# An attention and mixture layer on eight cores: the order of the first loads and of the first stage is changed

**Profiler page.** The page is one execution under the profiler, slowest core; times in us unless marked ns, Lnnn a source line. Parts: engine busy times, 40 slices in busy tenths (PEclk is TensorE's granted clock), DMA queues, the critical chain, the costliest instruction groups (busy, mean ns, idle before and its releaser), DMA issues.

```text
span 1098.0 us, 13995 instructions; the slowest of 8 cores (1094.9 to 1098.0 us)
## 1 busy us (share of the span) xinstructions
PE 1036.1 (94%) x4964; PEld 482.4 (44%) x5064; DVE 363.7 (33%) x576; ACT 386.7 (35%) x369; POOL 43.7 (4%) x86
## 2 busy tenths in 40 slices
PE   1488999999999999999999999999999999999998
PEld 1254444444444444444444444444444444444443
DVE  3146325333333433333343333333444421110111
ACT  3257515334433543333354334334555520000000
POOL 2000010000000000000000000000000000000000
PEclk9989999999999999999999999999999999999999
DMA  9955024120201422020242202027200745666621
GB/s 214 226 176 179 14 42 81 33 39 1 39 16 32 69 39 39 1 39 1 39 78 39 39 1 39 1 39 154 39 1 1 116 113 129 151 153 153 134 58 68
DMA packets 21522, 77.53 MB, mean 71 GB/s; under 512 B 2768, under 2 KB 2768, under 8 KB 19408
## 3 DMA queue, kind: packets, MB, share of 16 engines
q0 software_dynamic: 11808, 43.03, 22.9%
q1 hardware_dynamic: 5040, 25.21, 7.1%
q10 hardware_dynamic: 4608, 8.39, 2.1%
HBM read 111.26 MB, written 8.39 MB: 109 GB/s over the span
## 4 chain that ended last, share of the span: by engine, by line
PE 92%; DMA 3%; ACT 2%; issue 1%; DVE 1%; POOL 0%; ACTq 0%; DVEq 0%; POOLq 0%
PE FB L537 20%; PE FB L543 15%; PE FB L540 10%; PE AV L580 10%; PE SC L564 10%; PE SC L629 5%; PE FB L629 5%; PE FB L620 4%; PE FB L493 4%; PE SC L620 4%; DMA v<-ar 3%; PE FB L549 2%; PE SC L475 1%; DVE st_s L281 1%; ACT v L419 1%
## 5 line engine op out<-in xcount | busy, mean ns | idle before, releaser
L451 ACT ACTIVATE p<-SC,cst_s 128x1024 bf16<-128x1024 f32 x256 | 284.5, 1114 | 391.2 <-PE SC L564 350.5
L537 PE MATMUL FB<-xn_s,wk 128*128 128x512 bf16 x1000 | 236.4, 379 | 1.9 <-DVE v L344 0.6
L543 PE MATMUL FB<-wv_s,xn_s 128*128 128x512 bf16 x756 | 178.7, 379 | 0.6
L379 DVE TENSOR_TENSOR sum<-sum,p 128x1024 bf16<-128x1024 bf16 x224 | 154.0, 688 | 41.0 <-ACT p L451 31.2
L580 PE MATMUL AV<-p,v 128*128 128x512 bf16 x502 | 150.1, 379 | 4.3 <-ACT p L451 3.8
L537 PEld LDWEIGHTS FB<-xn_s,wk 128*128 128x128 bf16 x1024 | 100.2, 98 | 121.2 <-issue 0.7
L564 PE MATMUL SC<-q,k 128*128 128x512 bf16 x503 | 150.1, 379 | 1.4 <-DVE q L342 0.9
L540 PE MATMUL FB<-xn_s,wq 128*128 128x512 bf16 x500 | 123.4, 379 | 0.7
L543 PEld LDWEIGHTS FB<-wv_s,xn_s 128*128 128x128 bf16 x768 | 75.1, 98 | 90.6
L340 DVE CAST k<-FB 128x512 bf16<-128x512 f32 x64 | 44.3, 692 | 176.4 <-PE FB L537 176.4
L344 DVE CAST v<-FB 128x512 bf16<-128x512 f32 x48 | 33.2, 692 | 147.2 <-PE FB L543 147.2
(11 more groups left out here) (75 smaller groups left out, 605.8 us busy)
## 6 DMA issues: line engine op xcount, KB each, us to landing
attn_s<-x SPq DMA_DIRECT2D x16, 1024.0 KB, 6.9
wv_s<-wv POOLq DMA_DIRECT2D x16, 512.0 KB, 14.9
wk<-wk POOLq DMA_DIRECT2D x16, 512.0 KB, 6.2
wq<-wq POOLq DMA_DIRECT2D x16, 512.0 KB, 8.2
v<-xr SPq DMA_DIRECT2D x16, 512.0 KB, 4.9
y<-v ACTq DMA_DIRECT2D x32, 256.0 KB, 2.9
wv_s<-wb POOLq DMA_DIRECT2D x10, 512.0 KB, 7.0
wv_s<-wo POOLq DMA_DIRECT2D x6, 512.0 KB, 9.3
```

What stands on the lines that cost most here:

```text
L379: v.tensor_add(sum_s[h % 2], sum_s[h % 2], p_s[n % NP]).then_inc(p_sum, 1)
L451: s.activation(p_s[n % NP], SC[n % 2], AF.Exp, bias=cst_s[:, 2:3], scale=SCALE).then_inc(p_ex, 1)
L537: m = t.matmul(fbank(n), lhsT=wk_s[a % 2][:, c * DH:(c + 1) * DH], rhs=xn(c)[:, b * NB:(b + 1) * NB], start=(c == 0), stop=(c == ND - 1))
L543: m = t.matmul(fbank(n), lhsT=xn(c)[:, b * 128:(b + 1) * 128], rhs=wv_s[:, c * NB:(c + 1) * NB], start=(c == 0), stop=(c == ND - 1))
```

**Starting point.**

| | before |
|---|---|
| median of the runs | 1099.91 us |
| lowest, highest | 1097.81 us, 1170.95 us |
| the profiled execution: its time | 1099.6 us |
| its span on the slowest core, and on all cores | 1098.0 us, 1094.9 to 1098.0 us |
| TensorE busy, share of the span | 1036.1 us, 94% |
| VectorE, ScalarE, GpSimd busy | 363.7 us, 386.7 us, 43.7 us |
| TensorE waits for ScalarE's `center`, up to 170 us | 30.7 us in 8 waits |
| TensorE waits for the weights of A and the router | 15.6 us in 1 wait |

**Task.**

```python
xn = _layernorm(x, axis=-1)            # (x - mean) / sqrt(var + 1e-5)
q = heads(xn @ Wq.T); k = heads(xn @ Wk.T); v = heads(xn @ Wv.T)   # 16 heads of 128
probs = softmax(q @ k.T * 128 ** -0.5, axis=-1)
attn = merge(probs @ v) @ Wo.T

base_out = xn @ W_base.T + b_base
expert_idx = argmax(softmax(xn @ router_W.T))                      # one of 8
h = einsum('bsd,erd->bser', xn, A) * onehot(expert_idx)            # rank 16 each
delta = einsum('bser,eor->bso', h, Bw)
out = x + attn + base_out + delta * 2.0
```

**Patch.** All 16 chunks of x move from SyncE's queue to GpSimd's, and are issued there between the weights: chunk 0, half of V's weights, chunk 1, the other half, chunks 2 and 3, A and the router, chunks 4 to 11, the weights of head 0, chunks 12 to 15, the weights of head 1. The products of A and the router for a chunk are computed beside V of the chunk three later (`LAG`). From chunk 4 on (`EARLY`) the transposes of the next chunk go ahead of V, `center` runs two chunks ahead and `stats` and `rstd` three. VectorE's `shift` is taken out of `stats`, and one more activation with `Ln` stands ahead of ScalarE's loop.

```diff
@@ -26,6 +26,8 @@
 EPS = 1e-5
 NP = 4
 NX = 4
+LAG = 3
+EARLY = 4
 JE = 3
 JORDER = list(range(JE, ND)) + list(range(JE))
 PRE, POST = 10, 22
@@ -204,12 +206,7 @@
 
         @block.sync
         def _(e):
-            for tc in range(NT):
-                if tc == 1:
-                    e.dma_start(out=eye_s, in_=eye_d).then_inc(ld_eye, 16)
-                if tc >= NX:
-                    e.wait_ge(xt_ok, tc - NX + 1)
-                e.dma_start(out=xst[tc % NX], in_=x_d[tc * 128:(tc + 1) * 128, :]).then_inc(ld_x[tc % NX], 16)
+            e.dma_start(out=eye_s, in_=eye_d).then_inc(ld_eye, 16)
             e.dma_start(out=bb_s, in_=bb_d).then_inc(ld_bb, 16)
             e.dma_start(out=first_s, in_=first_d).then_inc(ld_first, 16)
             for j in range(ND):
@@ -227,19 +224,32 @@
                 e.dma_start(out=wk_s[h % 2], in_=wk_d[h * 128:(h + 1) * 128, :]).then_inc(ld_wk[h % 2], 16)
                 e.dma_start(out=wq_s[h % 2], in_=wq_d[h * 128:(h + 1) * 128, :]).then_inc(ld_wq[h % 2], 16)
 
-            def load_v(g):
-                for q in range(4):
+            def load_v(g, lo=0, hi=4):
+                for q in range(lo, hi):
                     e.dma_start(out=wv_s[:, q * W:(q + 1) * W],
                                 in_=wv_d[(4 * g + q) * 128:(4 * g + q + 1) * 128, :]).then_inc(ld_wv[q], 16)
+
+            def load_x(lo, hi):
+                for tc in range(lo, hi):
+                    if tc >= NX:
+                        e.wait_ge(xt_ok, tc - NX + 1)
+                    e.dma_start(out=xst[tc % NX], in_=x_d[tc * 128:(tc + 1) * 128, :]).then_inc(ld_x[tc % NX], 16)
 
             def load_t(i):
                 kind, j = tiles[i]
                 src = wb_d if kind == "b" else wo_d
                 e.dma_start(out=wt_s[i % 8], in_=src[j * 128:(j + 1) * 128, :]).then_inc(ld_wt[i % 8], 16)
 
-            load_v(0)
+
+            load_x(0, 1)
+            load_v(0, 0, 2)
+            load_x(1, 2)
+            load_v(0, 2, 4)
+            load_x(2, 4)
             e.dma_start(out=arw_s, in_=ar_d).then_inc(ld_ar, 16)
+            load_x(4, 12)
             load_kq(0)
+            load_x(12, NT)
             load_kq(1)
             e.dma_start(out=bw_s, in_=bw_d).then_inc(ld_bw, 16)
             for h in range(2, H):
@@ -272,6 +282,7 @@
             v.memset(cst_s[:, 0:1], EPS).then_inc(cst_ok, 1)
             v.memset(cst_s[:, 1:2], 0.0).then_inc(cst_ok, 1)
             v.memset(cst_s[:, 2:3], SHIFT).then_inc(cst_ok, 1)
+            v.memset(cst_s[:, 3:4], 1.0).then_inc(cst_ok, 1)
             v.memset(ones_s, 1.0).then_inc(cst_ok, 1)
 
             def stats(tc):
@@ -281,8 +292,10 @@
                     v.bn_stats(st[:, q * 6:(q + 1) * 6], xst[tc % NX][:, q * NB:(q + 1) * NB]).then_inc(bn_ok, 1)
                 v.wait_ge(bn_ok, 4 * (tc + 1))
                 v.bn_aggr(mv_s[:, 2 * tc:2 * tc + 2], st).then_inc(mv_ok, 1)
+
+            def shift(tc):
+                v.wait_ge(mv_ok, tc + 1)
                 v.wait_ge(rs_ok, tc + 1)
-                v.wait_ge(mv_ok, tc + 1)
                 v.scalar_tensor_tensor(nr_s[:, tc:tc + 1], mv_s[:, 2 * tc:2 * tc + 1], -1.0,
                                        rs_s[:, 2 * tc + 1:2 * tc + 2], ALU.mult, ALU.mult).then_inc(nr_ok, 1)
 
@@ -296,13 +309,26 @@
                 v.tensor_copy(ar_s[:, tc * AW:(tc + 1) * AW],
                               AV[:, (tc % 2) * NB:(tc % 2) * NB + AW]).then_inc(ar_ev, 1)
 
-            for tc in range(NT + 2):
-                if tc < NT:
-                    stats(tc)
-                if 1 <= tc <= NT:
-                    xn_half(tc - 1)
-                if 2 <= tc < NTC + 2:
-                    ar_copy(tc - 2)
+            for tc in range(3):
+                stats(tc)
+                shift(tc)
+                if tc < 2:
+                    xn_half(tc)
+            for tc in range(2, EARLY + 1):
+                stats(tc + 1)
+                xn_half(tc)
+                shift(tc + 1)
+            stats(EARLY + 2)
+            shift(EARLY + 2)
+            for tc in range(EARLY, NT + LAG):
+                if tc + 3 < NT:
+                    stats(tc + 3)
+                if tc + 1 < NT:
+                    xn_half(tc + 1)
+                if tc + 3 < NT:
+                    shift(tc + 3)
+                if tc - LAG - 1 < NTC:
+                    ar_copy(tc - LAG - 1)
 
 
             ar3 = ar_s.rearrange("p (t w) -> p t w", t=NTC)
@@ -397,7 +423,10 @@
 
         @block.scalar
         def _(s):
-            s.wait_ge(cst_ok, 4)
+            s.wait_ge(cst_ok, 5)
+
+
+            s.activation(rc_s[:, 0:4], cst_s, AF.Ln, bias=cst_s[:, 3:4], scale=0.0)
 
             def rstd(tc):
                 s.wait_ge(mv_ok, tc + 1)
@@ -423,15 +452,24 @@
                 s.wait_ge(v_mm, tc + 1)
                 s.copy(v_s[0][:, tc * NB:(tc + 1) * NB], fbank(tc)).then_inc(v_ev, 1)
 
-            for tc in range(NT + 2):
-                if tc < NT:
-                    rstd(tc)
-                if 1 <= tc <= NT:
-                    xn_half(tc - 1)
-                if tc < NT:
-                    center(tc)
-                if tc >= 2:
-                    v_copy(tc - 2)
+            for tc in range(EARLY + 1):
+                rstd(tc)
+                center(tc)
+                if tc >= 1:
+                    v_copy(tc - 1)
+                xn_half(tc)
+            rstd(EARLY + 1)
+            center(EARLY + 1)
+            rstd(EARLY + 2)
+            for tc in range(EARLY, NT + 1):
+                if tc + 2 < NT:
+                    center(tc + 2)
+                if tc + 1 < NT:
+                    xn_half(tc + 1)
+                if tc + 3 < NT:
+                    rstd(tc + 3)
+                if tc > EARLY:
+                    v_copy(tc - 1)
 
             def reciprocal(h):
                 s.wait_ge(sum_mm, h + 1)
@@ -477,11 +515,15 @@
                     m.then_inc(tr_mm, 1)
 
             def v_first(tc):
-                own = tc < NTC
+                own = tc - LAG
+                along = 0 <= own < NTC
                 if tc >= 2:
                     t.wait_ge(v_ev, tc - 1)
-                    if own:
-                        t.wait_ge(ar_ev, tc - 1)
+                if along:
+                    if own == 0:
+                        t.wait_ge(ld_ar, 16)
+                    if own >= 2:
+                        t.wait_ge(ar_ev, own - 1)
                 for c in range(ND):
                     if c == 0:
                         t.wait_ge(xa_ok, tc + 1)
@@ -489,24 +531,26 @@
                         t.wait_ge(xb_ok, tc + 1)
                     if tc == 0 and c % 4 == 0:
                         t.wait_ge(ld_wv[c // 4], 16)
-                    lhs = xn(c)[:, tc * 128:(tc + 1) * 128]
-                    m = t.matmul(fbank(tc), lhsT=lhs, rhs=wv_s[:, c * NB:(c + 1) * NB], start=(c == 0), stop=(c == ND - 1))
+                    m = t.matmul(fbank(tc), lhsT=xn(c)[:, tc * 128:(tc + 1) * 128],
+                                 rhs=wv_s[:, c * NB:(c + 1) * NB], start=(c == 0), stop=(c == ND - 1))
                     if c == ND - 1:
                         m.then_inc(v_mm, 1)
-                    if own:
-                        if tc == 0 and c == 0:
-                            t.wait_ge(ld_ar, 16)
-                        m = t.matmul(AV[:, (tc % 2) * NB:(tc % 2) * NB + AW], lhsT=lhs,
+                    if along:
+                        m = t.matmul(AV[:, (own % 2) * NB:(own % 2) * NB + AW],
+                                     lhsT=xn(c)[:, own * 128:(own + 1) * 128],
                                      rhs=arw_s[:, c * AW:(c + 1) * AW], start=(c == 0), stop=(c == ND - 1))
                         if c == ND - 1:
                             m.then_inc(ar_mm, 1)
 
             t.wait_ge(ld_eye, 16)
-            for tc in range(NT + 1):
-                if tc < NT:
-                    transposes(tc)
-                if tc >= 1:
-                    v_first(tc - 1)
+            for tc in range(EARLY):
+                transposes(tc)
+                v_first(tc)
+            transposes(EARLY)
+            for tc in range(EARLY, NT):
+                if tc + 1 < NT:
+                    transposes(tc + 1)
+                v_first(tc)
 
             def fill(h, lo, hi):
 
```

**Forecast.** Transfers were to bound the lead-in until V of chunk 4 at about 45 us, then TensorE: 60 us, plus 3 to 4 us for the clock, put K at 109 us, 24 us sooner. Forecast 1075 us, range 1064 to 1086.

**After the run.** New time over old: 0.984, so faster.

| | before | after |
|---|---|---|
| median of the runs | 1098.93 us | 1081.14 us |
| lowest | 1097.81 us | 1080.81 us |
| ratio after to before, 95% interval | | 0.984 (0.9821 to 0.9859) |
| span of the profiled execution | 1098.0 us | 1079.5 us |
| first K product | 133.09 us | 114.40 us |

The kernel became 1.6% faster. The highest run of each kernel, 1170.95 us before and 1299.27 us after (one die at a clock of 0.81 to 0.82), is left out of the ratio. The last line of the table is span minus start of the first K product: 1098.0 - 133.09 and 1079.5 - 114.40. What lies behind that product has changed by 0.2 us only, so the whole gain, 18.7 us, was made ahead of it.

The account below looks back on a forecast made before the run.

Parts of the forecast that it names:

- transfers bound the start and TensorE the rest: Ahead of the first K product: transfers limit until V of chunk 4 can start at about 45 us, then TensorE.
- the weights of A and the router were the wait to be removed: At the start: up to 41 us the V products wait for these weights.
- each microsecond gained ahead of K stays to the end: Behind the first K product: its start, 24 us sooner, stays to the end because TensorE is busy throughout.
- within 2%: Whole kernel: forecast outcome that the time changes by no more than 2%, chance 0.36.
- faster by over 2%: Whole kernel: forecast outcome that the time falls by more than 2%, chance 0.6.
- the other side: x in the software queue: 16.8 MB take 107 us, kernel ends near 1110 us; slower by over 2% had chance 0.04.
- The step that failed: Lead-in: first issue about 36 us, 7 us to transposes, 1.05 us transposes, about 1 us copies; V of chunk 4 about 45 us.
- the four before it fit into the waits: Lead-in: the four chunks ahead of chunk 4 fit into the waits, so its V can start at about 45 us.
- The term behind it: From V of chunk 4 to K: 12 chunks of 4.5 us, seven times 16 narrow products at 0.9 us: 60 us; clock extra.
- 3 to 4 us for a lower clock: Ahead of K: early gaps lower the granted clock as between 56 and 60 us (0.57), adding 3 to 4 us.
- the forecast of 109 us: Start of the first K product: 105 us plus 3 to 4 us for the clock, 24 us sooner than 133.09 us.

**Why the prediction held, and where its sum was off.**

**The cause of the gain.** The first K product, with which the rest of the kernel begins and which is called K below, came 18.7 us sooner because TensorE waited 18.9 us less ahead of it: it was busy for 86.0 us up to K before and for 86.2 us after, and waited 47.1 us before and 28.2 us after. The largest wait that went, 15.6 us, stood at V of chunk 0, which needed the weights of A and the router only because their products stood between its own. The first stage finishes V of chunk 0 at 28.3 us instead of 48.1 us, as the start of ScalarE's copy shows, first before, then after:

```profile
48.13 0.59 ACT L424 CAST v<-FB 128x512 bf16<-128x512 f32 x1 [18.97 <-PE FB L493]
```

```profile
28.30 0.59 ACT L453 CAST v<-FB 128x512 bf16<-128x512 f32 x1 [2.48 <-PE FB L534]
```

K follows with nearly the same distance: 85.0 us later before (133.1 - 48.1), 86.1 us later after (114.4 - 28.3). In five of six variants with parts of the change the distance lay between 83.7 and 86.9 us. The sixth, with the single queue and the lag of A and the router but without the new order, finished V of chunk 0 at 32.5 us and then idled 4.3 us for chunk 2; its distance is 87.9 us. So the gain follows, to within some 2 us, the time by which V of chunk 0 ends sooner.

**All three parts are needed, because three things hold V of chunks 0 and 1, one behind the other.** The first is the wait for the weights of A and the router, to 41.4 us before. Moving their products three chunks back (the lag) does away with it: that alone brought K to 120.8 us and the kernel to 1087.4 us, and the changed kernel without it fell back to 126.4 us and 1092.9 us. The second is the last quarter of V's weights, which landed at 34.7 to 35.1 us while x had a queue of its own, and at 26.3 us in the single queue; with two queues the changed kernel took 1090.2 us, K at 123.6 us. The third is the order on TensorE: as long as the transposes of chunk 1 stand ahead of V of chunk 0, and those of chunk 2 ahead of V of chunk 1, V waits for chunks of x that come later in the single queue; without the new order the kernel took 1086.5 us, K at 120.4 us. The parts don't add up: taken out of the whole, lag, queue and order cost 12.0, 9.2 and 6.0 us at K, 27.2 us together for a gain of 18.7 us.

**What was right.** The prediction said that transfers bound the start and TensorE the rest, that the weights of A and the router were the wait to be removed, and that each microsecond gained ahead of K stays to the end. The rest of the span after K took 964.9 us before and 965.1 us after. It gave 1075 us with a range of 1064 to 1086 us; measured were 1081.1 us. The gain of 1.6% falls into "within 2%", to which it had given a chance of 0.36, and not into "faster by over 2%", which had 0.6. The loss that it named as the other side, x moving through the software queue at the weights' pace per written byte, didn't come: up to 140 us, 22.10 MB in two queues took 60.1% of the engines' time, and 22.05 MB in one, with the queue changed alone, 61.4%.

**The step that failed** is the one that let V of chunk 4 start at about 45 us: the end of chunk 4's transfer at 36 us, 7 us of normalising, 2 us of transposes and copies, and "the four before it fit into the waits". It started at 56.5 us. In the kernel after, VectorE's statistics of chunk 4, ScalarE's normalising of it, and the transposes of chunk 5 ahead of V of chunk 4:

```profile
41.16 2.47 DVE L292 BATCH_NORM_STATS2 st_s<-attn_s 128x6 f32<-128x512 f32 x4 [1.92 <-DMA attn_s<-x]
```

```profile
46.02 2.09 ACT L448 ACTIVATE v<-attn_s,nr_s,rs_s 128x2048 bf16<-128x2048 f32 x1 [0.41 <-DVE nr_s L299]
```

```profile
54.70 1.85 PE L513 MATMUL SC<-eye_s,v 128*128 128x128 bf16 x16 [4.55 <-ACT v L448]
56.34 0.63 PE L534 MATMUL FB<-wv_s,xn_s 128*128 128x512 bf16 x1
```

Two things, nearly equal, kept the transposes of chunk 4 to 49.1 us. One is the transfer: chunk 4 of x could be read at 41.2 us and not at 36, and was normalised at 48.1 us. The other is the lead-in, through which the chain of waits passes. There the chunks follow one another: the transposes of a chunk stand behind V of the one before, the copies behind the transposes, and VectorE's and ScalarE's next steps behind the copies. The transposes of chunks 1 to 5 began at 28.0, 36.2, 42.9, 49.1 and 54.7 us, 6.7 us for each chunk. So the four chunks did not fit into the waits; but as chunk 4 was normalised only 1.0 us before its transposes began, a quicker lead-in with the same transfers would have gained 1 us at most there. On top, the new order puts the transposes of chunk 5 ahead of V of chunk 4, and TensorE idles 4.55 us for them. With the two exchanged V of chunk 4 started at 49.9 us, yet K came only 1.35 us sooner: TensorE then idled 3.6 us ahead of V of chunk 5 and worked at a lower clock behind that.

**The term behind it was too large, and took back half of the error.** From the start of V of chunk 4 to K the prediction had 60 us and 3 to 4 us for a lower clock, some 64 us; it took 57.9 us (114.4 - 56.5). In the trace 12 V take 12 x 3.45 = 41.4 us, the ten transposes left 10 x 0.89 = 8.9 us and the seven sets of narrow products about 0.9 us each: 56.6 us. The prediction had counted twelve transposes at 1.05 us. The clock cost about 1 us there: the first four products of V of chunk 4 came 0.54 us apart, with the narrow one between, where later ones come 0.27 us apart. So 11.5 us too late and 6 us too fast make the 5.4 us by which K missed the forecast of 109 us. That the two errors partly cancelled is luck: with the first alone the sum would have given 1086.5 us, just outside the range.

**What the new order brings, and what it costs.** Compare the changed kernel with the one that has the single queue and the lag but the old order (K at 120.4 us). Up to K TensorE waits 28.2 us instead of 38.5 us. Of these 10.4 us, 6.6 us are gained until the transposes of chunk 2 begin (36.2 and 36.7 us), where V of chunks 0 and 1 go ahead of the transposes of chunks 1 and 2, and 3.8 us behind that, where from 54.7 us to K TensorE was busy for all of 59.7 us. But the same products keep it busy 4.4 us longer, 86.2 us against 81.9 us, because more of them run at the lower clock: the granted clock up to 36 us is 0.91 on average against 0.99, and the 16 products of V of chunk 2 take 5.23 us against 3.62 us. So 6.0 us are left. Which of this the order on TensorE brings, and which the normalising further ahead, is not shown, since no run separates them.

**Two queues against one.** Where both queues had transfers waiting, V's last quarter of weights landed 8 to 9 us later than in one queue in the order of use. The Trainium skill says of this, in "DMA: Bandwidth & Descriptors", section "Queues, rings and completion order", that each DMA engine takes turns between the queues that have work for it; by that rule x and the weights share the engines and a transfer needed early pays for the others. The trace agrees: with two queues the quarters of V's weights and the chunks of x came in turn (in the changed kernel with two queues the last three quarters at 22.4, 29.1 and 34.7 us; with the lag alone chunks 1, 2 and 3 at 16.3, 22.7 and 29.0 us), and the last quarter at 34.7 to 35.1 us against 26.3 us in one queue, at the same DMA share of about 1.0.

**What to carry to other kernels.**

Find the product with which the steady part begins, and list everything that stands ahead of it: the transfers, but also what merely precedes it in the engines' programs. If several things hold it one behind the other, removing one shows only the distance to the next, and a part that gains 0.4 us in one combination can gain 9 us in another; so judge such parts by taking each out of the whole as well as alone. Running ahead must be built up in a lead-in that costs its own waits and, here, 4.4 us of work at a lower clock; what it saves has to be set against them.

**What was unexpected in the hardware's behaviour.**

- The first chunk of x, first in the single queue and issued at 1.56 us, could be read only at 10.0 us (9.4 to 9.8 us in the four other runs with that queue). In its own queue, issued at 1.06 us beside the same weights, it was there at 7.0 to 8.0 us. Being first in a queue did not mean landing soon: the DMA engines had been busy for 68% of the first 10 us, 6.8 us, where a chunk takes 3.2 us of them, so what stood behind it was already moving. It cost nothing here, as V of chunk 0 waited 3.6 us for its weights after that.
- After the wait of 4.55 us (50.2 to 54.7 us), 16 transposes took 1.85 us instead of 0.89 us, and V's first products came at half their later rate, 0.43 us for 512 columns against 0.22 us. The granted clock read 1.00 to 54 us, 0.88 from 54 to 55 us, 0.50 (1.2 GHz) from 55 to 58 us, and 1.00 from 59 us on. The Trainium skill, "TensorE: Matmul & The Clock Gate", section "Part 1: The HAM clock gate", says that the idle state of TensorE is the throttled one; the trace agrees in the durations, while the granted clock fell only as the work began again.

The first of these as VectorE's timeline shows it, in the kernel after:

```profile
10.00 2.47 DVE L292 BATCH_NORM_STATS2 st_s<-attn_s 128x6 f32<-128x512 f32 x4 [8.56 <-DMA attn_s<-x]
```

and with the lag alone, where x has its own queue:

```profile
7.03 2.47 DVE L282 BATCH_NORM_STATS2 st_s<-attn_s 128x6 f32<-128x512 f32 x4 [5.62 <-DMA attn_s<-x]
```
